# Moving quantisation's last pass and the loads of the last eight token tiles

**Trace summary.** The page is one execution under the profiler, slowest core; times in us unless marked ns, Lnnn a source line. Parts: engine busy times, 40 slices in busy tenths (PEclk is TensorE's granted clock), DMA queues, the critical chain, the costliest instruction groups (busy, mean ns, idle before and its releaser), DMA issues.

```text
span 491.2 us, 7578 instructions; the slowest of 8 cores (482.1 to 491.2 us)
## 1 busy us (share of the span) xinstructions
PE 461.7 (94%) x2362; PEld 221.9 (45%) x2362; DVE 214.0 (44%) x431; ACT 147.5 (30%) x326; POOL 101.1 (21%) x86
## 2 busy tenths in 40 slices
PE   6699999999979887599999999999999999999997
PEld 2245875545434333244444444444444444444443
DVE  6349877858686253445443232301035141424111
ACT  4444776644421001022232323101232231223001
POOL 0001321119872243123011002022002000100220
PEclk9999999999999999899999999999999999999999
DMA  7996899800106995965029714242107031341521
GB/s 182 332 337 200 254 327 246 237 5 8 21 18 172 187 222 185 233 217 196 4 44 222 116 37 131 44 128 65 44 1 139 18 70 26 84 105 23 128 87 43
DMA packets 68838, 63.11 MB, mean 128 GB/s; under 512 B 57376, under 2 KB 57504, under 8 KB 68032
## 3 DMA queue, kind: packets, MB, share of 16 engines
q1 hardware_dynamic: 63904, 44.22, 35.6%
q0 software_dynamic: 4896, 18.42, 12.8%
HBM read 42.76 MB, written 8.39 MB: 104 GB/s over the span
## 4 chain that ended last, share of the span: by engine, by line
PE 73%; DMA 10%; POOL 8%; DVE 3%; issue 3%; SPq 2%; ACT 1%; DVEq 0%; POOLq 0%; ACTq 0%
PE bank L506 21%; PE bank L469 19%; PE bank L456 11%; PE bank L538 8%; PE bank L530 7%; PE bank L371 5%; DMA xs<-xall 4%; DMA xn<-wqk 3%; POOL xn L873 3%; POOL xn L876 2%; POOL xn L870 2%; DMA xr<-xown 2%; PE bank L428 1%; DMA xs<-pr 1%; POOL xr L843 1%
## 5 line engine op out<-in xcount | busy, mean ns | idle before, releaser
L469 PE MATMUL bank<-xnT,qT 128*128 128x512 bf16 (+1 forms) x528 | 116.6, 369 | 1.6 <-ACT qT L586 0.8
L685 DVE TENSOR_REDUCE negm<-bank 128x1 f32<-128x512 f32 (+1 forms) x72 | 47.5, 660 | 118.8 <-PE bank L469 97.1
L506 PE MATMUL bank<-xn,xs 128*128 128x512 bf16 x400 | 91.1, 379 | 0.4 <-DMA xs<-pr 0.4
L596 ACT ACTIVATE pr<-bank,negm 128x512 bf16<-128x512 f32 (+1 forms) x72 | 47.8, 665 | 134.7 <-DVE negm L685 131.6
L469 PEld LDWEIGHTS bank<-xnT,qT 128*128 128x128 bf16 x528 | 51.2, 98 | 59.3 <-issue 3.4
L530 PE MATMUL bank<-weff,xnT 128*128 128x512 bf16 x256 | 62.7, 391 | 11.5 <-DVE xr L735 9.6
L506 PEld LDWEIGHTS bank<-xn,xs 128*128 128x128 bf16 x400 | 39.1, 98 | 46.9 <-issue 0.8
L456 PE MATMUL bank<-xnT,m_sb 128*128 128x512 bf16 (+1 forms) x320 | 58.2, 336 | 0.9 <-ACT xnT L586 0.7
L883 POOL DMA_DIRECT2D out<-xr x15 | 8.3, 555 | 241.9 <-DVE xr L735 241.9
L735 DVE TENSOR_TENSOR xr<-bank,xr 128x512 f32<-128x512 f32 x32 | 22.0, 690 | 56.3 <-PE bank L538 51.5
L530 PEld LDWEIGHTS bank<-weff,xnT 128*128 128x128 bf16 x256 | 25.1, 100 | 43.5 <-issue 15.7
(11 more groups left out here) (78 smaller groups left out, 373.6 us busy)
## 6 DMA issues: line engine op xcount, KB each, us to landing
xs<-xall SPq DMA_DIRECT2D x22, 512.0 KB, 5.9
xr<-xown POOLq DMA_DIRECT2D x16, 512.0 KB, 4.6
out<-xr POOLq DMA_DIRECT2D x15, 512.0 KB, 3.9
xnT<-xall SPq DMA_DIRECT2D x10, 512.0 KB, 16.8
xn<-wqk SPq DMA_DIRECT2D x8, 512.0 KB, 11.0
xnT<-wqk SPq DMA_DIRECT2D x8, 512.0 KB, 18.0
xn<-wker SPq DMA_DIRECT2D x4, 1024.0 KB, 13.4
wv_sb<-wvT POOLq DMA_DIRECT2D x2, 1024.0 KB, 15.7
```

The lines of the kernel that those rows point to most:

```text
L469: mm = t.matmul(ps_s[n % 2][:, 0:w], q_of(p)[:, cc * 512 + (p % 4) * 128:cc * 512 + (p % 4 + 1) * 128], tokens_T[:, b, cc, 0:w], start=(cc ...
L506: mm = t.matmul(ps_px[h][:, :], prob[:, k * 128:(k + 1) * 128], xn[:, L * C + h * 512:L * C + (h + 1) * 512], start=(L == 0), stop=(last a ...
L596: s.activation(out=pr[n % 8][:, 0:w], in_=ps_s[n % 2][:, 0:w], func=AF.Exp, bias=negm[p % 2][:, b:b + 1], scale=1.0, accum_out=lsum[p % 2] ...
L685: v.reduce_max(negm[p % 2][:, b:b + 1], ps_s[n % 2][:, 0:w], axis=AX.X, negate=True).then_inc(v_mx, 1)
```

**Starting point.**

| | before |
|---|---|
| time, median of 3 (range) | 492.22 us (492.06 to 492.53) |
| time of the profiled execution | 492.7 us |
| span of its slowest core | 491.2 us |
| busy: TensorE, VectorE, ScalarE, GpSimd | 461.7, 214.0, 147.5, 101.1 us |
| residual tile (xr<-xown): median to landing | 4.6 us |
| the residual transfer issued at 179.98 us | 8.35 us |

**Reference program.**

```python
def simulate_quantize_int4(w):
    scale = jnp.max(jnp.abs(w)) / INT4_QMAX            # 7.0
    q = jnp.clip(jnp.round(w / scale), -8.0, 7.0)
    return q * scale
...
w = simulate_quantize_int4(kernel)
y = jnp.einsum('bsd,df->bsf', x, w) + bias
lora = jnp.einsum('bsr,rf->bsf', jnp.einsum('bsd,dr->bsr', x, a), b)
return y + lora
...
xn = _layernorm(x, axis=-1)
x = x + attention(xn, Wq, Wk, Wv) + ffn(xn, kernel, bias, a, b)
```

**Change tried.** GpSimd keeps the first two passes of quantisation. The subtraction of the rounding constant goes to ScalarE (`qa`), the multiplication by the scale into VectorE's addition (`qd`). The last eight token tiles (`ld24` to `ld31`) get four new slots in `xnT`, where their transposes will later stand; their loads wait for the eighth output tile, and the transposes (`xd24` on) for the last normalisation. The turned probabilities' buffers wait for the 24th token tile instead of the last. The order tables of all engines change; the orders of SyncE, and of TensorE around output tile 0, are shown.

```diff
-X_SLOT = [n % 6 if n < 16 else n % 2 for n in range(NT)]
+X_SLOT = [n % 6 for n in range(16)] + [n % 2 for n in range(16, 24)] + [6 + n % 4 for n in range(24, NT)]
...
 TENSOR_ORDER = """
...
-t4.0 pt3 s5.1 t4.1 s5.2 x4.0 t4.2 x4.1 x4.2 s6.0 t5.0 s6.1 t5.1 x5.0 s6.2 t5.2 x5.1 s6.3 x5.2 s7.0
-s7.1 s7.2 t6.0 t6.1 x6.0 t6.2 x6.1 s7.3 f0.0 w0.0 f0.1 w0.1 f1.0 w1.0 f1.1 w1.1 f2.0 w2.0 f2.1 w2.1
...
+pt3 t4.0 s5.2 t4.1 x4.0 t4.2 x4.1 x4.2 s6.0 s6.1 t5.0 s6.2 t5.1 x5.0 t5.2 x5.1 x5.2 s6.3 s7.0 f0.0
+w0.0 f0.1 w0.1 f1.0 w1.0 f1.1 w1.1 f2.0 w2.0 f2.1 w2.1 t6.0 s7.1 f3.0 w3.0 f3.1 w3.1 f4.0 w4.0 f4.1
...
 SYNC_ORDER = """
...
-ld19 xd17 ld20 xd18 ld21 xd19 xd20 ld22 xd21 ld23 ld24 xd22 ld25 xd23 pd6 ld26 ld27 ld28 ld29 pd7
-ld30 ld31 td8.0 td8.1 td8.2 xd24 td8.3 xd25 td8.4 xd26 xd27 xd28 xd29 xd30 td9.0 xd31 td9.1 pd8
...
+ld19 xd17 ld20 xd18 ld21 xd19 xd20 ld22 xd21 ld23 pd6 xd22 pd7 xd23 td8.0 td8.1 td8.2 ld24 ld25
+td8.3 ld26 td8.4 ld27 td9.0 pd8 td9.1 td9.2 ld28 td9.3 td9.4 ld29 ld30 ld31 pd9 td10.0 td10.1 td10.2
+td10.3 td10.4 xd24 td10.5 xd25 xd26 xd27 xd28 xd29 xd30 xd31 td11.0 td11.1 td11.2 td11.3 pd10 td11.4
...
+    xs += [xnT32[:, 6 * 2048 + i * C:6 * 2048 + (i + 1) * C] for i in range(4)]
...
+            elif kind == "qa":
+                s.wait_ge(g_q2, i + 1)
+                if i == 0:
+                    s.wait_ge(v_eps, 2)
+                s.activation(out=wk32[i], in_=wk32[i], func=AF.Identity,
+                             bias=unmagic[:, 0:1]).then_inc(a_qz, 1)
...
+        v.memset(unmagic[:, :], -MAGIC).then_inc(v_eps, 1)
...
             elif kind == "qd":
-                v.wait_ge(g_q3, i + 1)
+                v.wait_ge(a_qz, i + 1)
...
-                v.tensor_tensor(out=weff[:, i * C:(i + 1) * C], in0=wk32[i],
-                                in1=weff[:, i * C:(i + 1) * C], op=ALU.add).then_inc(v_q, 1)
+                v.scalar_tensor_tensor(out=weff[:, i * C:(i + 1) * C], in0=wk32[i],
+                                       scalar=scol[:, 0:1], in1=weff[:, i * C:(i + 1) * C],
+                                       op0=ALU.mult, op1=ALU.add).then_inc(v_q, 1)
...
             if kind == "ld":
...
+                if n == 24:
+
+                    y.wait_ge(t_w[1], 8)
...
             elif kind == "xd":
...
                 if i == 24:
-                    y.wait_ge(t_w[1], 8)
+
+                    normalised(y, NT - 1)
...
             elif kind == "td":
...
                 if n == CH0[PROB_TURNED]:
-                    normalised(y, NT - 1)
+                    normalised(y, 23)
...
-            g.wait_ge(g_q2, i + 1)
-            g.tensor_scalar(out=wk32[i], in0=wk32[i], scalar1=-MAGIC, scalar2=scol[:, 0:1],
-                            op0=ALU.add, op1=ALU.mult).then_inc(g_q3, 1)
```

More of the change, by code:

```diff
@@ L87 @@
 wu0 ab0 ab1 ab2 ab3 ab4 ab5 ab6 ab7 m0.0 m0.1 m0.2 m0.3 m1.0 m1.1 m1.2 m1.3 m2.0 m2.1 m2.2 m2.3 mz0
-mz1 xt0 xt1 mz2 mz3 q0 xt2 xt3 q1 q2 q3 q4 q5 q6 xt4 q7 q8 xt5 q9 q10 xt6 q11 q12 xt7 q13 q14 xt8
-q15 s0.0 xt9 s1.0 xt10 s2.0 xt11 s2.1 t0.0 q16 x0.0 t1.0 s3.0 pt0 q17 x1.0 t2.0 s3.1 pt1 t2.1 x2.0
-xt12 x2.1 q18 xt13 q19 pt2 q20 q21 xt14 q22 xt15 q23 t3.0 s4.0 s4.1 t3.1 x3.0 gm0 s4.2 x3.1 s5.0
-t4.0 pt3 s5.1 t4.1 s5.2 x4.0 t4.2 x4.1 x4.2 s6.0 t5.0 s6.1 t5.1 x5.0 s6.2 t5.2 x5.1 s6.3 x5.2 s7.0
-s7.1 s7.2 t6.0 t6.1 x6.0 t6.2 x6.1 s7.3 f0.0 w0.0 f0.1 w0.1 f1.0 w1.0 f1.1 w1.1 f2.0 w2.0 f2.1 w2.1
@@ L93 @@
[L93 to L103, removed]
+mz1 mz2 xt0 xt1 mz3 q0 q1 q2 q3 xt2 xt3 q4 q5 xt4 q6 q7 xt5 q8 q9 s0.0 q10 q11 q12 xt6 q13 q14 xt7
@@ new lines @@
+xt8 q15 s1.0 s2.0 xt9 t0.0 s2.1 x0.0 t1.0 xt10 s3.0 x1.0 xt11 t2.0 s3.1 pt0 q16 t2.1 pt1 x2.0 x2.1
+q17 q18 xt12 q19 xt13 q20 pt2 q21 q22 xt14 q23 xt15 t3.0 s4.0 s4.1 t3.1 x3.0 s4.2 gm0 x3.1 s5.0 s5.1
+pt3 t4.0 s5.2 t4.1 x4.0 t4.2 x4.1 x4.2 s6.0 s6.1 t5.0 s6.2 t5.1 x5.0 t5.2 x5.1 x5.2 s6.3 s7.0 f0.0
+w0.0 f0.1 w0.1 f1.0 w1.0 f1.1 w1.1 f2.0 w2.0 f2.1 w2.1 t6.0 s7.1 f3.0 w3.0 f3.1 w3.1 f4.0 w4.0 f4.1
+w4.1 t6.1 s7.2 x6.0 t6.2 x6.1 s7.3 t6.3 x6.2 x6.3 f5.0 w5.0 f5.1 w5.1 t7.0 f6.0 t7.1 x7.0 t7.2 x7.1
@@ new lines @@
+t7.3 x7.2 x7.3 w6.0 f6.1 w6.1 q24 q25 q26 q27 q28 q29 q30 q31 f7.0 s8.0 s8.1 w7.0 s8.2 s8.3 f7.1
+s8.4 s9.0 s9.1 w7.1 f8.0 s9.2 x8.0 s9.3 x8.1 s9.4 x8.2 x8.3 x8.4 s10.0 s10.1 f8.1 s10.2 x9.0 s10.3
+x9.1 s10.4 x9.2 x9.3 s10.5 x9.4 w8.0 w8.1 s11.0 s11.1 f9.0 f9.1 x10.0 x10.1 s11.2 s11.3 x10.2 s11.4
+x10.3 s11.5 x10.4 x10.5 w9.0 w9.1 q32 q33 q34 q35 q36 q37 q38 q39 f10.0 s12.0 s12.1 x11.0 s12.2
+s12.3 x11.1 s12.4 x11.2 x11.3 s12.5 x11.4 s12.6 x11.5 w10.0 s13.0 s13.1 x12.0 s13.2 s13.3 x12.1
+s13.4 x12.2 x12.3 s13.5 x12.4 s13.6 x12.5 x12.6 f10.1 w10.1 s14.0 s14.1 f11.0 s14.2 w11.0 x13.0
@@ L104 @@
+s14.3 x13.1 s14.4 x13.2 x13.3 s14.5 x13.4 s14.6 s14.7 x13.5 x13.6 f11.1 w11.1 s15.0 s15.1 f12.0
+s15.2 w12.0 x14.0 s15.3 x14.1 s15.4 x14.2 x14.3 s15.5 x14.4 s15.6 s15.7 x14.5 x14.6 x14.7 f12.1
+w12.1 f13.0 f13.1 w13.0 w13.1 f14.0 f14.1 x15.0 x15.1 w14.0 w14.1 x15.2 x15.3 x15.4 x15.5 x15.6
+x15.7 f15.0 pt15 w15.0 f15.1 w15.1
 """
 SCALAR_ORDER = """
-ca1 ab0 ab1 cw1 ab2 ab3 ab4 ab5 ab6 ab7 cw3 cw5 cw7 cw9 mo0.0 mo0.2 cw11 cw13 cw15 mo1.4 mo1.6 ln0
-mo2.0 mo2.2 mo3.6 xt0 ln1 xt1 mo3.4 q0 xt2 ln2 xt3 q1 q2 q3 q4 ln3 q5 q6 xt4 q7 q8 xt5 q9 ln4 q10
@@ L109 @@
[L109 to L117, removed]
+ca1 ab0 ab1 cw1 ab2 ab3 ab4 ab5 ab6 ab7 cw3 cw5 cw7 cw9 mo0.0 mo0.2 cw11 cw13 mo1.4 mo1.6 cw15 mo2.0
+mo2.2 ln0 mo3.6 mo3.4 xt0 xt1 ln1 q0 q1 q2 q3 xt2 ln2 xt3 q4 q5 xt4 q6 ln3 q7 xt5 q8 q9 q10 ln4 q11
@@ new lines @@
+e0.0 q12 xt6 q13 q14 xt7 al0 q15 ln5 xt8 e1.0 t0.0 al1 xt9 e2.0 px0 t1.0 al2 xt10 e2.1 e3.0 xt11
+t2.0 px1 e3.1 t2.1 al3 q16 ln6 px2 q17 q18 xt12 q19 xt13 ln7 q20 q21 q22 xt14 q23 xt15 t3.0 ln8 e4.0
+t3.1 e4.1 e4.2 px3 al4 e5.0 qa0 t4.0 qa1 t4.1 e5.1 t4.2 qa2 e5.2 px4 al5 qa3 e6.0 qa4 t5.0 t5.1 qa5
+t5.2 e6.1 qa6 e6.2 qa7 px5 e6.3 al6 e7.0 t6.0 ln9 e7.1 t6.1 e7.2 t6.2 ln10 t6.3 e7.3 al7 px6 t7.0
+t7.1 t7.2 t7.3 ln11 px7 q24 q25 q26 q27 q28 q29 q30 q31 e8.0 e8.1 e8.2 e8.3 e8.4 al8 e9.0 e9.1 e9.2
@@ L118 @@
+e9.3 e9.4 ln12 al9 px8 e10.0 e10.1 ln13 e10.2 e10.3 e10.4 ln14 e10.5 px9 al10 ln15 e11.0 e11.1 e11.2
+e11.3 e11.4 e11.5 al11 px10 q32 q33 q34 q35 q36 q37 q38 q39 e12.0 e12.1 e12.2 e12.3 e12.4 e12.5
+e12.6 al12 px11 e13.0 e13.1 e13.2 e13.3 e13.4 e13.5 e13.6 al13 e14.0 e14.1 px12 e14.2 e14.3 e14.4
+e14.5 e14.6 e14.7 al14 e15.0 e15.1 px13 e15.2 e15.3 e15.4 e15.5 e15.6 e15.7 al15 px14 px15
 """
 VECTOR_ORDER = """
-ca0 cw0 ab0 ab1 ab2 ab3 ab4 ab5 ab6 ab7 cw2 cw4 cw6 cw8 cw10 mo0.1 mo0.3 cw12 cw14 mo1.5 mo1.7 st0.0
@@ L122 @@
[L122 to L137, removed]
@@ L138 @@
-w14.1 pt15 w15.0 w15.1
+ca0 cw0 ab0 ab1 ab2 ab3 ab4 ab5 ab6 ab7 cw2 cw4 cw6 cw8 mo0.1 mo0.3 cw10 cw12 mo1.5 cw14 mo1.7 st0.0
+st0.1 mo2.1 mo2.3 nm0 st1.0 mo3.7 st1.1 st2.0 mo3.5 nm2 st2.1 st3.0 nm4 st3.1 st4.0 nm6 st4.1 mx0.0
+st5.0 al0 nm8 st5.1 sc0 dg0 lt0 mx1.0 nm10 al1 mx2.0 dg1 lt1 mx2.1 sc1 al2 sc2 dg2 mx3.0 lt2 st6.0
+mx3.1 pt0 al3 st6.1 pt1 dg3 lt3 nm12 st7.0 sc3 st7.1 sc4 pt2 nm14 sc5 st8.0 sc6 st8.1 sc7 mx4.0 gs0
+mx4.1 ga0 mx4.2 al4 mx5.0 dg4 lt4 pt3 mx5.1 qd0 mx5.2 qd1 al5 qd2 mx6.0 dg5 qd3 lt5 qd4 mx6.1 qd5
@@ new lines @@
+mx6.2 qd6 mx6.3 qd7 al6 mx7.0 dg6 lt6 nm16 w0.0 nm17 w0.1 st9.0 w1.0 w1.1 w2.0 w2.1 st9.1 mx7.1 nm18
+nm19 w3.0 w3.1 w4.0 w4.1 mx7.2 st10.0 st10.1 nm20 mx7.3 nm21 al7 dg7 lt7 w5.0 w5.1 st11.0 st11.1
+nm22 nm23 w6.0 w6.1 mx8.0 mx8.1 w7.0 mx8.2 mx8.3 mx8.4 al8 ap8.0 lt8 ap8.1 mx9.0 ap8.2 mx9.1 ap8.3
+w7.1 ap8.4 mx9.2 mx9.3 st12.0 mx9.4 st12.1 al9 st13.0 ap9.0 lt9 ap9.1 mx10.0 ap9.2 nm24 ap9.3 mx10.1
+ap9.4 nm25 st13.1 mx10.2 nm26 mx10.3 nm27 mx10.4 st14.0 st14.1 mx10.5 st15.0 al10 nm28 st15.1 ap10.0
@@ new lines @@
+w8.0 ap10.1 w8.1 ap10.2 nm29 ap10.3 nm30 ap10.4 nm31 ap10.5 lt10 mx11.0 mx11.1 mx11.2 mx11.3 mx11.4
+mx11.5 al11 ap11.0 lt11 ap11.1 ap11.2 w9.0 ap11.3 ap11.4 w9.1 ap11.5 mx12.0 mx12.1 mx12.2 mx12.3
+mx12.4 mx12.5 mx12.6 al12 ap12.0 lt12 ap12.1 w10.0 ap12.2 ap12.3 mx13.0 ap12.4 ap12.5 mx13.1 ap12.6
+mx13.2 mx13.3 mx13.4 mx13.5 mx13.6 al13 ap13.0 lt13 ap13.1 ap13.2 ap13.3 ap13.4 ap13.5 w10.1 ap13.6
+mx14.0 mx14.1 mx14.2 w11.0 mx14.3 mx14.4 mx14.5 mx14.6 mx14.7 al14 ap14.0 lt14 ap14.1 ap14.2 ap14.3
@@ L139 @@
+ap14.4 ap14.5 ap14.6 ap14.7 w11.1 mx15.0 mx15.1 mx15.2 w12.0 mx15.3 mx15.4 mx15.5 mx15.6 mx15.7 al15
+ap15.0 lt15 ap15.1 ap15.2 ap15.3 ap15.4 ap15.5 ap15.6 ap15.7 w12.1 w13.0 w13.1 w14.0 w14.1 pt15
+w15.0 w15.1
 """
@@ L142 @@
 ld0 ld1 ld2 ld3 ld4 ld5 ld6 ld7 ld8 ld9 ld10 ld11 ld12 ld13 ld14 ld15 ld16 ld17 pd4 pd5 ld18 xd16
-ld19 xd17 ld20 xd18 ld21 xd19 xd20 ld22 xd21 ld23 ld24 xd22 ld25 xd23 pd6 ld26 ld27 ld28 ld29 pd7
-ld30 ld31 td8.0 td8.1 td8.2 xd24 td8.3 xd25 td8.4 xd26 xd27 xd28 xd29 xd30 td9.0 xd31 td9.1 pd8
[L145 to L148, removed]
+ld19 xd17 ld20 xd18 ld21 xd19 xd20 ld22 xd21 ld23 pd6 xd22 pd7 xd23 td8.0 td8.1 td8.2 ld24 ld25
+td8.3 ld26 td8.4 ld27 td9.0 pd8 td9.1 td9.2 ld28 td9.3 td9.4 ld29 ld30 ld31 pd9 td10.0 td10.1 td10.2
+td10.3 td10.4 xd24 td10.5 xd25 xd26 xd27 xd28 xd29 xd30 xd31 td11.0 td11.1 td11.2 td11.3 pd10 td11.4
```

(8 more changed lines are left out.)

**Forecast.** TensorE was taken to bound the kernel, busy 461.7 of 491.2 us. The gain 1.9 + 5.1 + 2.7 - 1.5 = 8.2 us gave 484.0 us, 8 times in 10 between 476.0 and 492.5 us.

**Effect.** The kernel now needs 0.65% more time.

The kernel became a little slower: 494.62 us median of 12 runs against 491.98 us for the kernel before on the same chips, ratio 1.0065 (95% interval 1.0042 to 1.0088). Both kernels now and then run with the cores of one die at a lower clock (the changed one up to 549 us), and the ratio leaves such executions out. The profiled execution took 495.83 us; its slowest core spans 494.3 us (before 491.2), the median core 491.3 (before 486.0). The cores also came closer together: 489.7 to 494.3 us against 482.1 to 491.2.

What follows compares the result with a forecast made beforehand.

Steps and rivals of the forecast that it cites:

- 9.7 us of waits and clock to be won: Around output tiles 0 to 7: 1.9 us weight wait, 5.1 us longest output-bank wait, 2.7 us of clock behind it.
- about 1.5 us lost to new small holes: Deduction from the expected gain for new small waits of TensorE, 1.5 us, place not named.
- The way to the other side: Deferred token tiles reach queries or scores of the last row tiles late: 10 us waiting against 6 won, 496 us; slower 0.18.
- the rival's: The slower outcome, chance 0.18: late deferred loads hold up the last row tiles' queries or scores, 496 us.
- The gain in the first half: Around output tiles 0 to 7, waits and low clock of TensorE removed, 8.2 us net.
- the greater part: Most gain comes from eight token tiles (4 MB) no longer loading beside residual tiles: 5.1 us wait, 2.7 us clock.
- the longest wait for an output bank, 5.1 us: Around output tiles 0 to 7, TensorE's longest wait for VectorE to empty a bank, 5.1 us, counted as gone.
- an earlier start would return only 1.9 us: Output tiles can start about 10 us earlier, but TensorE was busy until 144.2 us, so only 1.9 us returns.
- The price of the move: Eight quantisation passes of 1.12 to 1.29 us, some 10 us with gaps, go from GpSimd to lightly busy ScalarE.

**Why the prediction was wrong.**

**The main cause.** The change won 12.4 us on the median core up to query step 24, ahead of which TensorE's table holds the same steps in both kernels, and lost 18.2 us behind it. It lost them because SyncE's rewritten order puts the DMA transposes of three probability-weighted sums (output tiles 11, 12 and 13) behind five to eight transposes of a later row tile's probabilities. SyncE issues such a row of transposes one every 1.34 us, and TensorE waits 1.4, 4.2 and 7.7 us for them, 13.3 us in all, and loses about 5.3 us more because it resumes from the longer two at 1.2 GHz. With only these transposes and that of tile 14 moved forward in SyncE's order, and all else as changed, the kernel took 479.67 us: 0.9734 of the kernel before (0.9694 to 0.9774), and the loss behind step 24 fell from 18.2 to 1.1 us. With SyncE's order kept, and TensorE freeing the sums' buffer 30 us instead of 4 to 6.5 us before the transposes are issued, the waits grew to 21.9 us and one execution took 511.35 us. So it is the place in the queue that costs.

**The step that failed** is a term of the sum: from 9.7 us of waits and clock to be won the forecast took off "about 1.5 us lost to new small holes". That term measured 18.2 us, three waits for transposes of sums and the low clock behind them. I read the change as two moves and the order tables as their consequence, and did not follow the reordered tail of SyncE's table. It could have been priced: the new order names the places, and in the kernel before SyncE already issued its transposes 1.34 us apart (at 398.27 and 399.61 us), so eight in a row ahead of a sum are 8 x 1.34 = 10.7 us in line.

**The way to the other side** that I named, late token tiles holding up queries or scores in the stretch that was full, did not happen: on the slowest core TensorE is busy without a gap from 240 to 370 us in the changed kernel, and from 204 us to the end no core waits for a token tile. The sign was the rival's, the mechanism was not.

**The gain in the first half was right in kind and too small**: 8.2 us forecast net, 9.7 us before the deduction, 12.4 us measured on the median core. All waits for an emptied bank went, not only the longest, and the stretch from 146 to 214 us, where TensorE had been busy for 55.6 of 68 us, was busy throughout.

**What it came from was partly wrong.** I gave the greater part to the token tiles that no longer load beside the residual tiles, and hung the longest wait for an output bank, 5.1 us, on a residual transfer of 8.35 us. The chain of the kernel before has the transfer in it, but with a link that I had not read (start us, us, what):

```profile
179.98 8.35 DMA xr<-xown
...
188.47 2.35 POOL xr L843
...
191.71 0.82 DVE xn L675
...
194.78 7.98 DMA xs<-xall
202.85 0.08 DVE bst L647
...
204.41 0.70 DVE xr L735
...
205.25 3.57 PE bank L530 x8
```

Because the residual tile was late, VectorE came late to a normalisation (L675), and with it the slots came free late for the first two late token tiles. VectorE's table puts the statistics (L647) of these two tiles ahead of the addition (L735) that empties the bank, so VectorE stood waiting for their loads. The first of these loads was issued at 192.59 us, after the residual tile had landed (188.33 us), so they did not slow that transfer. On all eight cores VectorE waited so, 2.0 to 4.3 us a time, just ahead of the longest bank wait. With the late loads alone that wait was gone on every core, while two residual transfers on the slowest core still took about 8 us.

With TensorE's order as before, the late loads alone brought step 24 forward by 4.0 us, quantisation alone by nothing (216.8 against 216.4 us), both by 5.7 us; with the new order tables of all engines it is 12.4 (medians over the cores of one execution each). So more than half of the gain appears only with the new order, in which TensorE starts output tile 0 at 136.9 instead of 146.1 us. I had said that an earlier start would return only 1.9 us, since TensorE was busy until 144.2 us. One part of what the order does can be read: the wait for turned probabilities stayed with both parts in the old order (0.7 to 3.0 us on the cores), where ScalarE's table has a token tile's normalisation ahead of the copy that TensorE waits for, and is gone in the changed kernel, whose table has it behind. That an earlier finish of quantisation is worth more than the wait for it, since the output tiles can be spread between other work, is argued, not shown by a run that changes the order alone.

**The price of the move was nearly right.** I had put none on the passes of ScalarE. Its busy time rose from 147.5 to 156.0 us for eight passes, about 1.1 us each, and the last of them (133.3 to 134.4 us) stands in the chain to the 3.2 us that TensorE waits for the quantised weight; VectorE's combined operation took 1.67 us (median) against 1.90 for the plain addition before. GpSimd began its first bias addition at 133.3 instead of 142.4 us.

**The slowest core hid part of it.** The forecast rested on the core that waited most (9.6 us for output banks; the other cores had 4.3 to 8.5). With those waits gone the cores end within 4.6 us instead of 9.1, and the device time rose by 2.6 us, less than the 5.3 us that the median core lost.

The Trainium skill ("DMA: Bandwidth & Descriptors", section "Anatomy of one DMA — SWDGE (gpsimd) path") says that the DMA engines wait on no semaphore and that any such wait is done by the sequencer that issues the DMA, before dispatch. The section is about DMAs that GpSimd issues; for SyncE the traces agree: with one transpose put too early SyncE stood at its wait until 403.69 us, and the transpose behind it, whose input was ready at 398.66 us, was issued at 405.06.

**What to carry to other kernels.**

Where one queue issues DMAs of several kinds in a fixed order, price each by its place in line: here 1.34 us for every transpose ahead of it, and a stop of the whole line for one whose condition isn't met yet. Put a transfer that an engine will soon wait for directly behind the point where its buffer comes free, and not in front of it. The same goes for the table of an engine that computes: in the kernel before, VectorE's wait for a token tile's load stood ahead of the addition that TensorE needed, and TensorE waited 5.1 us. And when a change rewrites order tables, compare at a point that both orders share: it showed at once a gain of 12.4 us and a loss of 18.2 where the total showed only a small loss.

**What the runs showed of the hardware.**

The issue of a transpose took about the same time for both sizes here: 1.19 us of SyncE for a probability tile of 128 x 512 and 1.23 us for a sum of 128 x 1024.

What a wait costs TensorE beyond itself varied. In the changed kernel the eight products behind the 1.4 us wait took 1.89 us, the usual time, those behind 3.2 and 4.2 us took 3.41 and 3.57 us, at the lower clock. In the kernel with all four transposes moved forward, the sixteen products behind a wait of 2.05 us took 5.30 us instead of 3.62 on one core, while on another sixteen behind a wait of 1.9 us took 3.61 us, and the clock of that stretch stayed at 1.00.
